# Two score products a step, four banks for weighted values and halves made on GpSimd, in an early-fusion transformer layer

### What does this kernel compute?

```python
# attention, after a layer norm
qsq = jnp.sum(q * q, axis=-1)
dots = jnp.einsum('bhtd,bhsd->bhts', q, q)
score = -(qsq[..., :, None] + qsq[..., None, :] - 2.0 * dots)
scale = 1.0 / (a * bmax + EPS)      # a: norm of all of a head's queries, bmax: largest token norm
attn = jax.nn.softmax(ALPHA * score * scale, axis=-1)
out = jnp.einsum('bhts,bhsd->bhtd', attn, v)
out = jnp.transpose(out, (0, 2, 1, 3)).reshape(b, t, dim) @ W_proj + b_proj
# feed-forward, after a layer norm
gh = jax.nn.relu(jnp.einsum('bsd,hd->bsh', x, gfc1_w) + gfc1_b)
g = (jnp.einsum('bsh,eh->bse', gh, gfc2_w) + gfc2_b).mean(axis=1)
W1m = W1 + jnp.einsum('be,efd->bfd', g, tv_W1)
W2m = W2 + jnp.einsum('be,edf->bdf', g, tv_W2)
h = jax.nn.relu(jnp.einsum('bsd,bfd->bsf', x, W1m) + b1m[:, None, :])
out = jnp.einsum('bsf,bdf->bsd', h, W2m) + b2m[:, None, :]
res = x + out                        # then a layer norm with merged gain and bias
```

### What does the change do?

- The scores of a step are made by two products: the high and the low halves crossed, and one product whose partitions hold the high halves (64) and, in the other 64, the constant -0.5 against the squares of the queries. The product of low half by low half is no longer in the sum. ScalarE writes the squares beside the high halves, GpSimd copies the high halves into both new tiles (four copies an image).
- Weighted values go round four banks instead of three. The exponentials have three buffers instead of four, the values lie more densely, and the squares lie in the buffer of the rows.
- The high and low parts of three of the four pairs of heads are made by GpSimd; those of the last pair as before, by ScalarE and VectorE.
- The next image's rows are turned in two portions.
- One of two sets of gate products is left, with spare products between its parts, and the gates that it gave in a second form are made from the first.
- Two sets of hidden products stand between the first eight merges, in the place of spare products.

```diff
@@ -127,12 +127,12 @@
         low_high = sb("low_high", [P, HEADS, SE], F32R)
 
 
-        squared = sb("squared", [P, HEADS // 2, SE])
-        rounded_squares = sb("rounded_squares", [P, HEADS // 2, SE], F32R)
-        minus_half = sb("minus_half", [P, 2, P], F32R)
+        squared = [r[:].rearrange("p t d -> p (t d)")[:, 0:HEADS // 2 * SE].rearrange("p (k s) -> p k s", k=HEADS // 2) for r in rows]
+        shift_keys = sb("shift_keys", [P, HEADS, SE], F32R)
+        shift_queries = sb("shift_queries", [P, HEADS, SE], F32R)
         pick_squares = sb("pick_squares", [P, 2])
 
-        PROBS = 4
+        PROBS = 3
         probs = sb("probs", [P, PROBS, NT, SE])
 
...
@@ -211,15 +212,18 @@
             return [2, 3, 4, 1] if 2 * i + p + 2 == B else [2, 3, 4, 5]
 
         WARM_BANK, EARLY = 0, 7
-        REP_BANK, GE_BANK, POOL_GATES_BANK = 7, 6, 5
-        PV_BANKS = [2, 3, 4]
+        REP_BANK, POOL_GATES_BANK = 7, 5
+        PV_BANKS = [5, 2, 3, 4]
+        FOLLOWING_BANKS = [6, 7, 6]
+        PVS = len(PV_BANKS)
 
 
         def proj_banks(i, p):
             return [7, 5, 6] if 2 * i + p + 1 == B else [7, 2, 3]
 
         HP2 = HEADS // 2
-        QUERY_STEPS = 6
+        EARLY_PAIRS = HP2 - 1
+        QUERY_STEPS = 7
 
         def half(hd):
...
-                def begin(i, p):
+                def copy_keys(i, p):
+
+                    pool.wait_ge(squares_ready[p], QUERY_STEPS * HP2 * (i + 1))
+                    for k in range(2):
+                        for n, dst in enumerate((shift_keys, shift_queries)):
+                            if k or n:
+                                pool.wait_ge(keys_copied[p], 4 * i + 2 * k + n)
+                            nc.gpsimd.tensor_copy(dst[half(k), k::2, :], high_low[half(k), k::2, :].bitcast(F32)).then_inc(keys_copied[p], 1)
+
+                def find_top(i, p):
                     pool.wait_ge(top_ready[p], i + 1)
                     nc.gpsimd.partition_all_reduce(top_all[p][:], top[p][:], P,
                                                    bass.bass_isa.ReduceOp.max).then_inc(top_done[p], 1)
+
+                def add_bias(i, p):
                     pool.wait_ge(x1_ready[p], NT * i + NT)
                     for t, (at, n) in enumerate(TILES):
                         nc.gpsimd.tensor_tensor(h[p][0:n, t, :], h[p][0:n, t, :], proj_bias[0:n, :],
                                                 ALU.add).then_inc(biased[p], 1)
 
+                def begin(i, p):
+                    find_top(i, p)
+                    add_bias(i, p)
+
+                def halves_of_pairs(i, p):
+
+                    if i:
+                        pool.wait_ge(keys_copied[p], 4 * i + 4)
+                    pool.wait_ge(biased[1 - p], NT * (i + p))
+                    for k in range(EARLY_PAIRS):
+                        pool.wait_ge(divided[p], HEADS * i + 2 * k + 2)
+                        nc.gpsimd.tensor_copy(xT[p][:, 0, k, 0:S], attn[:, k % 2, 0:S]).then_inc(early_high[p], 1)
+                        pool.wait_ge(early_high[p], EARLY_PAIRS * i + k + 1)
+                        nc.gpsimd.tensor_tensor(xT[p][:, 1, k, 0:S], attn[:, k % 2, 0:S], xT[p][:, 0, k, 0:S].bitcast(F32),
+                                                ALU.subtract).then_inc(early_low[p], 1)
+
                 def unit(i, p, j, has_next, has_second):
 
+                    halves_of_pairs(i, p)
                     if has_second:
                         split_patches(2 * i + 2 + p)
+                        pool.wait_ge(patch_split, 2 * i + 2 + p)
+                    if has_next:
+                        if not has_second:
+                            pool.wait_ge(biased[1 - p], NT * j + NT)
+                        copy_keys(j, 1 - p)
+                        pool.wait_ge(keys_copied[1 - p], 4 * j + 4)
                     pool.wait_ge(x2_ready[p], NT * i + NT)
                     for t, (at, n) in enumerate(TILES):
                         nc.gpsimd.tensor_tensor(h[p][0:n, t, :], h[p][0:n, t, :], norm_bias[0:n, :],
...
-                begin(0, 0)
+                find_top(0, 0)
+                pool.wait_ge(top_done[0], 1)
+                copy_keys(0, 0)
+                pool.wait_ge(keys_copied[0], 4)
+                add_bias(0, 0)
 
...
 
-                def queries(i, p):
+                def queries(i, p, last=None):
 
                     pe.wait_ge(x1T_low[p], NT * i + NT)
+                    if last is not None:
+
+                        pe.wait_ge(divided[1 - p], HEADS * last + PVS + 1)
                     if i + p == 0:
                         pe.wait_ge(w_low, Q + 1)
...
@@ -466,14 +512,14 @@
 
                         pe.wait_ge(exp_done[p], NT * HEADS * i + k - 1)
                     dst, keys = ps[0:n, k % 2, 0:SE], high_low[:, hd, at:at + n]
-                    pe.matmul(dst, keys, high_low[:, hd, :], start=True, stop=False)
-                    pe.matmul(dst, keys, low_high[:, hd, :], start=False, stop=False)
-                    pe.matmul(dst, minus_half[:, hd % 2, 0:n], rounded_squares[:, hd // 2, :],
+                    pe.matmul(dst, keys, low_high[:, hd, :], start=True, stop=False)
+                    pe.matmul(dst, shift_keys[:, hd, at:at + n], shift_queries[:, hd, :],
                               start=False, stop=True).then_inc(score_mm[p], 1)
 
                 def first_scores(i, p):
 
                     pe.wait_ge(queries_split[p], 2 * HEADS * (i + 1))
+                    pe.wait_ge(keys_copied[p], 4 * i + 4)
                     pe.wait_ge(roots[p], 2 * i + 2)
                     scores(i, p, 0, 0)
...
@@ -484,10 +530,10 @@
 
                         at, n = TILES[s]
                         pe.wait_ge(exp_done[p], NT * HEADS * i + NT * hd + s + 1)
-                        if s == 0 and hd >= 3:
-
-                            pe.wait_ge(divided[p], HEADS * i + hd - 2)
-                        m = pe.matmul(ps[:, PV_BANKS[hd % 3], 0:SE], v[p][0:n, s, hd, :], probs[0:n, hd % PROBS, s, :],
+                        if s == 0 and hd >= PVS:
+
+                            pe.wait_ge(divided[p], HEADS * i + hd - PVS + 1)
+                        m = pe.matmul(ps[:, PV_BANKS[hd % PVS], 0:SE], v[p][0:n, s, hd // 2, hd % 2 * HD:hd % 2 * HD + P], probs[0:n, hd % PROBS, s, :],
                                       start=(s == 0), stop=(s == NT - 1))
                         if s == NT - 1:
...
@@ -508,16 +554,28 @@
                                 scores(i, p, hd + 1, s)
                             weighted(hd, s)
                         if hd == 3 and following is not None:
-                            turn_rows(*following, x1_ready, x1T_mm, X1T_BANKS)
+                            turn_rows(*following, x1_ready, x1T_mm, FOLLOWING_BANKS, range(2))
+                        if hd == 5 and following is not None:
+
+                            pe.wait_ge(x1T_low[1 - p], NT * following[0] + 1)
+                            turn_rows(*following, x1_ready, x1T_mm, FOLLOWING_BANKS, (2,))
 
                 def project(i, p):
 
                     if i + p == 0:
                         pe.wait_ge(w_low, PROJ + 1)
                     banks, last = proj_banks(i, p), 2 * i + p + 1 == B
+                    if last:
+
+                        pe.wait_ge(divided[p], HEADS * i + PVS + 1)
+                    if not last:
+                        pe.wait_ge(aT_low[p], i + 1)
                     for k in range(HP2):
 
-                        pe.wait_ge(aT_low[p], HP2 * i + (k + 1 if last else HP2))
+                        if k < EARLY_PAIRS:
+                            pe.wait_ge(early_low[p], EARLY_PAIRS * i + k + 1)
+                        elif last:
+                            pe.wait_ge(aT_low[p], i + 1)
                         for t, (at, n) in enumerate(TILES):
                             for r, (wk, xk) in enumerate(PARTS):
...
@@ -546,27 +604,24 @@
 
                 def gate_products():
 
-                    for bank, w, r, rows in ((REP_BANK, gfc2_rep, row_rep, P), (GE_BANK, gfc2T, gate_row, E)):
-                        flat = "p a b -> p (a b)"
-                        for m in range(DC):
-                            lhs = w[:, m].rearrange(flat) if w is gfc2_rep else w[:, m]
-                            pe.matmul(ps[0:rows, bank, 0:B], lhs, gate_sums_all[:, :, m], start=(m == 0), stop=False)
-                        lhs = r[:].rearrange(flat) if r is row_rep else r[:]
-                        t = pe.matmul(ps[0:rows, bank, 0:B], lhs, n_tokens[:], start=False, stop=True)
-                        t.then_inc(mix_mm, 1)
-                        keep_warm(2)
+                    for m in range(DC):
+                        pe.matmul(ps[:, REP_BANK, 0:B], gfc2_rep[:, m].rearrange("p a b -> p (a b)"), gate_sums_all[:, :, m],
+                                  start=(m == 0), stop=False)
+                        keep_warm(1)
+                    pe.matmul(ps[:, REP_BANK, 0:B], row_rep[:].rearrange("p a b -> p (a b)"), n_tokens[:],
```

(113 more changed lines are left out.)

### What did one profiled run look like?

One profiled execution on the slowest core, in us unless ns is written; L12 is line 12 of the kernel. 1 busy time (PEld: TensorE's weight loads), 2 busy tenths in 40 slices (PEclk: granted clock), 3 DMA queues, 4 the chain that ended last, 5 costly groups with the idle time before them and its releaser, 6 DMA issues. The chain is left out here.

```text
span 701.3 us, 13123 instructions; the slowest of 8 cores (694.8 to 701.3 us)
## 1 busy us (share of the span) xinstructions
PE 668.3 (95%) x4759; PEld 606.3 (86%) x4759; DVE 499.3 (71%) x922; ACT 442.7 (63%) x1048; POOL 345.7 (49%) x266
## 2 busy tenths in 40 slices
PE   8978999999999898999999999999999999999993
PEld 4757878877878676899999999999999999999992
DVE  3785684367357536155688899889988898889767
ACT  3365651872386373236678787878788878787742
POOL 2422401402020200206677878878787878787717
PEclk9988999999999899889999999999999999999998
DMA  9900004001100340186947766686568665875223
GB/s 203 280 30 1 1 1 141 0 1 33 74 0 1 126 178 0 33 274 174 287 151 211 246 174 193 201 255 184 196 180 270 203 164 195 251 226 150 82 65 128
DMA packets 25218, 97.54 MB, mean 139 GB/s; under 512 B 3250, under 2 KB 3378, under 8 KB 21826
## 3 DMA queue, kind: packets, MB, share of 16 engines
q1 hardware_dynamic: 25122, 96.67, 45.6%
q10 hardware_dynamic: 32, 0.03, 0.0%
HBM read 89.98 MB, written 6.72 MB: 138 GB/s over the span
## 5 line engine op out<-in xcount | busy, mean ns | idle before, releaser
L1389 POOL TENSOR_TENSOR sums<-sums,products 128x512 f32<-128x512 f32 x210 | 273.6, 1330 | 104.7 <-ACT products L1337 94.2
L1337 ACT ACTIVATE products<-tv_pool,pool_gates 128x256 f32<-128x256 f32 x420 | 187.5, 505 | 0.3 <-POOL sums L1389 0.3
L1182 PE MATMUL ps<-gates,tv 128*128 128x64 f32 x1536 | 182.7, 272 | 0.8 <-DVE w L1434 0.8
L1182 PEld LDWEIGHTS ps<-gates,tv 128*128 128x128 f32 x1536 | 181.9, 193 | 1.6 <-issue 1.0
L1282 ACT CAST w<-ps 128x512 fp32r<-128x512 f32 x98 | 57.4, 586 | 94.6 <-DVE ps L1429 92.2
L1216 PE MATMUL ps<-hid,w 128*128 128x274 f32 x720 | 106.0, 293 | 0.0
L1216 PEld LDWEIGHTS ps<-hid,w 128*128 128x128 f32 x720 | 95.9, 189 | 0.0
L1434 DVE TENSOR_TENSOR w<-ps,w 128x512 fp32r<-128x512 f32 x98 | 67.3, 687 | 24.3 <-ACT w L1282 23.5
L329 POOL TENSOR_TENSOR h<-h,norm_bias 98x512 f32<-98x512 f32 (+1 forms) x12 | 15.0, 1278 | 132.8 <-DVE rows L809 132.8
L1452 DVE TENSOR_TENSOR acc<-ps,acc 128x546 f32<-128x546 f32 x112 | 77.9, 715 | 0.1
L1429 DVE TENSOR_TENSOR ps<-ps,base 128x512 f32<-128x512 f32 x98 | 67.5, 689 | 9.3 <-PE ps L1182 9.3
(11 more groups left out here) (171 smaller groups left out, 953.3 us busy)
## 6 DMA issues: line engine op xcount, KB each, us to landing
tv<-tv_W SPq DMA_DIRECT2D x90, 512.0 KB, 8.2
tv_pool<-tv_W_pool SPq DMA_DIRECT2D x16, 1024.0 KB, 6.4
base<-shared_W SPq DMA_DIRECT2D x16, 512.0 KB, 7.9
x_scratch<-xT SPq DMA_DIRECT2D x2, 1096.0 KB, 6.1
x<-x_scratch SPq DMA_DIRECT2D x2, 1096.0 KB, 12.9
v<-w_qkv SPq DMA_DIRECT2D x2, 1024.0 KB, 19.0
tv<-tv_W SPq DMA_DIRECT2D x1, 2048.0 KB, 8.9
raw_patches<-x SPq DMA_DIRECT2D x3, 588.0 KB
```

The lines of the kernel that those rows point to most:

```text
L1182: m = pe.matmul(in_bank(c, k)[:, :, n * STRIPE:(n + 1) * STRIPE], lhs, gates[:], start=True, stop=True)
L1337: nc.scalar.activation(products[:, n // 2 % PRODUCTS, k], tv_pool[tc % 2][:, e], ACT.Copy, scale=pool_gates[:, 2 * pair + k, e:e + 1]).the ...
L1389: nc.gpsimd.tensor_tensor(total, total, products[:, m % PRODUCTS], ALU.add).then_inc(pooled, 1)
```

### How fast was the old version?

| what | before |
|---|---|
| time, median of 3 runs | 704.83 us (702.09 to 708.85) |
| the profiled execution | 703.13 us, span of its slowest core 701.3 us |
| TensorE busy over the span | 668.3 us (95%) |
| VectorE, ScalarE, GpSimd busy | 499.3, 442.7, 345.7 us |
| 120 to 180 us, attention: busy TensorE, VectorE, ScalarE, GpSimd | 58.6, 35.7, 33.6, 11.7 of 60 us, granted clock 1.00 |
| 56 to 104 us: TensorE busy, granted clock | 45.4 of 48 us, 0.93 |
| 180 to 300 us: TensorE busy, granted clock | 111.9 of 120 us, 0.94 |
| 300 to 700 us, feed-forward: TensorE, GpSimd busy | 389.1, 288.6 of 400 us, granted clock 0.99 |
| exponentials, 96 | 54.9 us, mean 580 ns |
| three spare products between two of the first eight merges | 0.94 us each group |

### Did it help?

Slower: a run takes 2.1% more time than it did.

| what | before | after |
|---|---|---|
| time, median | 704.83 us | 723.20 us (715.89 to 726.68, 5 runs) |
| ratio after to before | | 1.0212, 95% interval 1.0168 to 1.0256 |
| span of the cores, profiled execution | 694.8 to 701.3 us | 700.0 to 721.1 us |
| mean granted clock of the cores | 0.973 to 0.981 | 0.934 to 0.968 |
| TensorE busy in the slowest core | 668.3 us | 678.4 us |

The changed kernel is slower by 2.1% (1.7 to 2.6%), in two parts that the spans of the cores show at once. Seven of eight cores lie at 700 to 709 us, and one at 721; the time is that of the slowest.

The account below looks back on a forecast made before the run. TensorE was taken to bound attention and feed-forward: -12.5 (dropped products) + 2 (ScalarE) - 2 (division wait) - 1.5 (feed-forward start, gates) + 1 (between images) + 2 (first image's halves) = -11 us, giving 693.5 us, range 687 to 700.

Parts of the forecast that it names:

- only starts earlier: Feed-forward stage: bound by TensorE as well and only starting earlier, so the whole 11 us gain is on the path.
- The new gate products: Gate products: placed more densely, they give some 0.2 us.
- The stall: First image's attention: GpSimd, still at the second image's maximum and bias, delays the third pair's denominators; some 2 us lost.
- The gain of the dropped product: Attention: one 0.13 us product fewer in each of 96 steps, 12.5 us gained; a step takes about 0.72 us.
- ScalarE bound less than feared: Attention: three exponentials and one 0.4 us copy a head bring ScalarE close to binding; 2 us set against the gain.
- The weighted values' wait for VectorE's division: Attention: four banks and halves moved off ScalarE and VectorE mostly remove this wait; up to 3.0 us, 2 counted.
- GpSimd's copies of the keys: Between images: four copies of some 1.5 to 2.3 us fit in 14.8 us before the first score; 1 us left for this.
- The way to a loss that the prediction named: Each of four images: GpSimd holds first scores 4 to 5 us, TensorE's clock drops; about 709 us; slower by over 1% 0.05.
- The hidden products moved ahead: Feed-forward start: two groups of three spare products, 0.94 us each, make room for real ones; about 1.3 us gained.

### Why was the prediction wrong?

The forecast was a gain of 11 us, from 704.8 to 693.5; the kernel took 723.2 us, ratio 1.0212. A loss of over 1% had been given a chance of 0.05.

**The main cause is TensorE's half clock at the start of the feed-forward stage.** 9 of 40 cores, at least one in each of five executions, ran the first merges of weights at 1.2 GHz instead of 2.4; in the profiled execution one core had a granted clock of 0.68 from 290 to 350 us where another had 1.00, and made 298 products against 445. Such a fallen core takes 721.1 us (median), the others 703.8, and the slowest of eight is the time. The prediction held that the feed-forward stage "only starts earlier". That step failed twice: the stage started 3.1 us later (300.7 us instead of 297.6), and its own length is not free of what lies ahead of it.

Two runs show that a change of the work ahead of the boundary between the stages is enough. With nothing but 1.5 us of spare products added to the kernel before, ahead of the gate products, all 24 cores fell and it took 723.9 us, where 3 of 152 cores of the kernel before fell. With the changed attention kept, GpSimd making the first image's halves ahead of the second image's maximum, and gates and merges as before, all 16 cores fell, at 717 to 719 us, though the products at the boundary were row for row those of the kernel before. What the clock goes by is in part argued. The stretch of small gate products and 1.5 us of idle time at the boundary is weak, and the traces fit that its place against the clock's earlier changes decides: with the old gate products, cores whose first gate product came 43.05 to 43.44 us after the clock's recovery early in the fourth attention kept full clock, and those at 37.75 to 38.38, 40.62 to 40.97 and 44.57 to 45.85 us fell. The shorter fourth attention (22.9 to 17.9 us) moved that place. No run moved the place without changing the work before it. The new gate products, forecast at a gain of 0.2 us, spare most cores: with the old ones in the changed kernel 29 of 32 fell. Why the half clock then lasts 34 us with TensorE busy throughout stays open.

The Trainium skill, "TensorE: Matmul & The Clock Gate", section "What's actually happening", says that the monitor behind the clock runs freely and does not reset with the kernel, so that the same kernel meets it at varying phases; the traces agree as far as cores of one execution, with the same program, differ. The same section puts the penalty of the clock's ramp under 1% of a typical kernel's span; a fall in the middle of this kernel is another and larger loss, 17 us or 2.5%.

**The stall was seen, but sized at 2 us instead of 9.2, and without what follows it.** The prediction named the mechanism: GpSimd is still at the second image's maximum and bias when the first pair's halves are due. It took the bias's place in the old trace (70.97 to 74.70 us) as fixed. In the changed kernel GpSimd had copied keys from 42.4 to 50.9 us and got to that bias only at 77.21, while the attention's buffers had to be free earlier: the copy of the fifth head's denominators waits for the first pair's halves, which GpSimd makes behind that bias. ScalarE waited 9.28 us, TensorE 9.20, and in all eight cores the clock then halved for 10 to 14 us, 5.1 to 6.8 us lost. The first attention went from 24.4 to 32.7 us. With the halves put ahead of the second image's maximum it took 20.5 us, and the cores that didn't fall ended at 695.4 us instead of 703.8. Of the 12.2 us won there 4.9 were given back before the second attention. The maximum is a trap in the profile: 0.38 us of its own, but about 6 us ahead of it and 7 us behind it with no visible work. The Trainium skill, "GPSIMD Engine Reference", section "Instruction dispatch", puts the first call of freshly loaded code at about 6 us with no visible instruction; the trace agrees ahead of the maximum (5.77 us), and the 6.98 us behind it come on top.

**The gain of the dropped product was right in mechanism and nearly in size.** A step went from 0.85 to 0.72 us, and the undisturbed second and third attentions from 21.3 to 18.9 us each. ScalarE bound less than feared: three exponentials and a copy fitted. The weighted values' wait for VectorE's division, 3.0 us, is gone; whether by the fourth bank or by the halves that GpSimd now makes, no run parts. The fourth attention won 5.0 us, twice as much. It begins at half clock in both kernels (3.3 to 4.3 us before, 2.4 to 5.2 after), and it alone has no rows of a next image to turn; how the difference divides is not shown.

**GpSimd's copies of the keys cost almost nothing on the path.** They were forecast at 1.5 to 2.3 us each; they took 1.1 us, but two of the first image 3.0 us, beside VectorE's two-input operations on 128x2048 elements, and ended before the first scores. The way to a loss that the prediction named, GpSimd holding the first scores for 4 to 5 us at each image and the clock falling behind those waits, did not come about; the clock fell, but behind other waits. The stretches between attentions still grew by 1.0, 2.3 and 0.8 us, partly by single half-clock stretches and by 0.9 us of waiting for the turned rows' last low part.

**The hidden products moved ahead lost 2 us instead of winning 1.3.** Two sets of hidden products had taken the place of spare products between the first eight merges. TensorE came earlier to a merge whose buffer waits for VectorE and ScalarE, stood for 1.77 us, and in five of the seven cores not fallen the clock halved a few microseconds later. With the merges as before the stage took 401.3 us instead of 403.2.

The sum for a core that didn't fall, from the profiles: +8.3 (first attention), -4.8 (second and third), -5.0 (fourth), +4.1 (between them), +0.5 (to the boundary) make 3.1 us, and the feed-forward stage adds 1.9. The slowest core, a fallen one, lies 17.3 us above the typical one; before, the slowest lay 2.7 us above it (702.1 and 699.4). Together 3.1 + 1.9 + 17.3 - 2.7 = 19.6 us; measured were 18.4.

### What carries over to other kernels?

When a change shortens or moves TensorE's work, each weak stretch behind it (small products, an idle boundary) may land where the clock halves. So compare the granted clock by stage and the spans of all cores, not busy time, before a change is judged; here 1.5 us of spare products, harmless by themselves, took 24 of 24 cores to half clock and the time from 704 to 724 us. And work handed to an in-order engine is priced from where that engine stands in the new order, with its unseen time, not from the rows of its own operations.

### What was unexpected of the hardware?

- A halved clock can last with TensorE busy all the time: in the fallen core of the changed kernel from 301.7 to 335.8 us, and for 44 us in all eight profiled cores of the kernel in which only the change in attention was kept. In the one core of the kernel before that was at half clock as the boundary came, it lasted from 295.2 to 302.1 us only.
- The sharpness: with the new gates, the three profiled cores that fell began the feed-forward stage 46.16 to 46.19 us after the clock's recovery early in the fourth attention; eleven at 46.20 to 46.36 us did not fall, nor did one at 45.87. Three falls are few, so the edge may be less sharp than it looks.
- A wait of 1.5 to 2 us of TensorE, cheap by itself, was followed in many cores by 3.4 us at half clock some microseconds later.
